# Sparse attention in a five-engine loop: one turn handles four tiles of 128 queries instead of two

### Which function is being tuned?

```python
# sparse: 4 batches, 1024 tokens, 16 heads of 16
scores = jnp.einsum('bhqd,bhkd->bhqk', q, k) / np.sqrt(hd).astype(np.float32)
vals, idx = jax.lax.top_k(scores, 16)
sparse = jnp.zeros_like(flat_scores).at[rows, idx.reshape(-1, 16)].set(vals.reshape(-1, 16)).reshape(scores.shape)
attn = jax.nn.softmax(sparse, axis=-1)
out = jnp.einsum('bhqk,bhkd->bhqd', attn, v)
...
# dense: 4 heads of 64, one key and one value for all
scores = jnp.einsum('bhsd,btd->bhst', Q, Kc) * scale
attn = jax.nn.softmax(scores, axis=-1)
out = jnp.einsum('bhst,btd->bhsd', attn, Vc)
```

### What was edited?

The two tiles of a round become four: 80 units of straight-line code, 2 rounds a batch. The buffers keep their number, so what was indexed by the tile in its round (0 or 1) is now indexed by that modulo 2, and the counts that the semaphores wait for follow the new numbering. The order of the instructions of each engine in time stays as it was.

```diff
-ROUNDS = QT // 2
+AT_ONCE = 4
+ROUNDS = QT // AT_ONCE
...
-        U = 2 * TU
+        U = AT_ONCE * TU
...
         def tile(bi, r, k):
-            return (bi * ROUNDS + r) * 2 + k // TU
+            return (bi * ROUNDS + r) * AT_ONCE + k // TU
...
-            n = (bi * ROUNDS + r) * (U + 2) + k + (k > TU + 3)
+            n = (bi * ROUNDS + r) * (U + AT_ONCE) + k + max(k - 4, 0) // TU
...
-            return (bi * ROUNDS + r) * (U + 2) + (TU + 4 if k < TU else U + 1 if phase == "drain" else U + 1 + 4)
+            n = (bi * ROUNDS + r) * (U + AT_ONCE) + k // TU
+            return n + (U if phase == "drain" else k // TU * TU + TU + 4)
...
-                             accum_out=sums[:, u // TU, u % TU:u % TU + 1]).then_inc(exped, 1)
+                             accum_out=sums[:, u // TU % 2, u % TU:u % TU + 1]).then_inc(exped, 1)
...
-                                o[j][:, u // TU].unsqueeze(1)).then_inc(stored[u // TU], 16)
+                                o[j][:, u // TU % 2].unsqueeze(1)).then_inc(stored[u // TU % 2], 16)
...
-                t, half = tile(bi, r, u), u // TU
+                t, half = tile(bi, r, u), u // TU % 2
...
-                e.wait_ge(stored[half], 32 * (bi * ROUNDS + r + 1))
+                e.wait_ge(stored[half], 32 * ((bi * ROUNDS + r) * (AT_ONCE // 2) + u // TU // 2 + 1))
```

More of the change, by code:

```diff
@@ L555, in tile @@
         def tile(bi, r, k):
-            return (bi * ROUNDS + r) * 2 + k // TU
+            return (bi * ROUNDS + r) * AT_ONCE + k // TU
         def turns_before(bi, r, k, phase):
-            n = (bi * ROUNDS + r) * (U + 2) + k + (k > TU + 3)
+            n = (bi * ROUNDS + r) * (U + AT_ONCE) + k + max(k - 4, 0) // TU
             return n if phase == "first" or k > 3 else n - 1
         def pT_uses(bi, r, k, phase):
-            return (bi * ROUNDS + r) * (U + 2) + (TU + 4 if k < TU else U + 1 if phase == "drain" else U + 1 + 4)
+            n = (bi * ROUNDS + r) * (U + AT_ONCE) + k // TU
+            return n + (U if phase == "drain" else k // TU * TU + TU + 4)
         def sparse_no(bi, r, k):
-            return (bi * ROUNDS + r) * (2 * HEADS0) + k // BLKU * GROUP + k % BLKU
+            return (bi * ROUNDS + r) * (AT_ONCE * HEADS0) + k // BLKU * GROUP + k % BLKU
         @b.sync
@@ L641, in scores @@
                     else:
-                        m = e.matmul(pS[:, u % 2, keys], q[:, h, bass.ds((r * 2 + u // TU) * P, P)], k[:, h, keys],
+                        m = e.matmul(pS[:, u % 2, keys], q[:, h, bass.ds((r * AT_ONCE + u // TU) * P, P)], k[:, h, keys],
                                      start=True, stop=True)
@@ L754, in store @@
                     e.dma_start(scr[f"o{j}"].rearrange("(t p) d -> p t d", p=P)[:, bass.ds(t, 1), :],
-                                o[j][:, u // TU].unsqueeze(1)).then_inc(stored[u // TU], 16)
+                                o[j][:, u // TU % 2].unsqueeze(1)).then_inc(stored[u // TU % 2], 16)
             long_ticks(e, BATCH, ROUNDS, U, [(0, copy), (4, exp), (5, copy_turned), (8, outputs_out), (12, store)])
             for j in range(2):
-                e.wait_ge(stored[j], 32 * (BATCH * ROUNDS + 1))
+                e.wait_ge(stored[j], 32 * (TILES // 2 + 1))
         @b.vector
```

### Where does the old version spend its time?

One profiled execution on the slowest core, in us unless ns is written; L12 is line 12 of the kernel. 1 busy time (PEld: TensorE's weight loads), 2 busy tenths in 40 slices (PEclk: granted clock), 3 DMA queues, 4 the chain that ended last, 5 costly groups with the idle time before them and its releaser, 6 DMA issues. The chain is left out here.

```text
span 3759.6 us, 79294 instructions
## 1 busy us (share of the span) xinstructions
PE 3098.5 (82%) x22624; PEld 2093.4 (56%) x22625; DVE 2922.5 (78%) x5191; ACT 2401.7 (64%) x4110; POOL 2516.9 (67%) x1422
## 2 busy tenths in 40 slices
PE   8788888888878888787888878877989857699899
PEld 5455555555555555555555545545767634588566
DVE  5599999999999999999999999974633345455444
ACT  3388888888888888888888888873434423122111
POOL 3489888998888898889889988874620056800221
PEclk9888788887888887888888888887999978899999
DMA  6900100420010321001140100105522265522332
GB/s 216 226 30 21 38 21 25 78 51 23 24 38 22 61 61 33 22 25 37 38 78 22 37 22 24 37 8 182 177 86 82 73 205 200 176 67 67 127 118 89
DMA packets 233448, 278.84 MB, mean 74 GB/s; under 512 B 29012, under 2 KB 198740, under 8 KB 232788
## 3 DMA queue, kind: packets, MB, share of 16 engines
q1 hardware_dynamic: 202866, 214.31, 19.8%
q0 software_dynamic: 16384, 48.25, 3.7%
q10 hardware_dynamic: 13794, 11.43, 0.9%
HBM read 136.03 MB, written 137.89 MB: 73 GB/s over the span
## 5 line engine op out<-in xcount | busy, mean ns | idle before, releaser
L838 POOL TENSOR_SCALAR at_w<-at_sb,at_m 128x784 f32<-128x784 f32 x512 | 1148.0, 2242 | 225.1 <-DVE at_m L798 199.9
L652 PE MATMUL at_pT<-ident,at_w 128*128 128x128 f32 x5120 | 858.1, 321 | 302.0 <-ACT at_wT L737 269.5
L652 PEld LDWEIGHTS at_pT<-ident,at_w 128*128 128x128 f32 x5120 | 683.9, 164 | 714.0 <-ACT at_wT L737 488.5
L841 POOL TENSOR_TENSOR at_w<-at_w,at_sb 128x784 f32<-128x784 f32 x512 | 949.6, 1855 | 42.7
L715 ACT ACTIVATE at_sb<-at_pS 128x1024 f32<-128x1024 f32 x640 | 670.3, 1048 | 321.2 <-PE at_pS L640 219.8
L737 ACT ACTIVATE at_wT<-at_pT 128x512 f32<-128x512 f32 x1280 | 705.6, 618 | 4.4 <-PE at_pT L652 3.7
L798 DVE MAX8 at_m<-at_cut 128x8 f32<-128x1024 f32 x512 | 628.8, 1228 | 46.7 <-DVE at_cut L793 3.9
L773 DVE MAX8 at_m<-at_sb 128x8 f32<-128x1024 f32 x512 | 620.1, 1211 | 34.6 <-ACT at_sb L715 20.8
L726 ACT ACTIVATE at_w<-at_w,at_negm 128x1024 f32<-128x1024 f32 x512 | 596.9, 1166 | 44.0 <-POOLq L833 21.8
L793 DVE MATCH_REPLACE8 at_cut<-at_m,at_sb 128x1024 f32<-128x1024 f32 x512 | 618.3, 1208 | 0.5 <-issue 0.5
L642 PE MATMUL at_pS<-st_k,st_q 96*128 96x512 bf16 x1024 | 348.7, 426 | 48.1 <-issue 41.8
(11 more groups left out here) (264 smaller groups left out, 3871.6 us busy)
## 6 DMA issues: line engine op xcount, KB each, us to landing
scr_xs<-at_zero SPq DMA_DIRECT2D x28, 1408.0 KB, 6.3
e_xb<-scr_xs SPq DMA_DIRECT2D x144, 128.0 KB, 2.0
scr_ys<-e_yb SPq DMA_DIRECT2D x144, 128.0 KB, 1.7
st_q<-scr_qP SPq DMA_DIRECT2D x96, 128.0 KB, 4.7
st_k<-scr_kP SPq DMA_DIRECT2D x96, 128.0 KB, 6.9
scr_o<-at_o ACTq DMA_DIRECT2D x64, 128.0 KB, 1.8
rt_o<-scr_o SPq DMA_DIRECT2D x16, 512.0 KB, 4.7
e_raw<-in_e_w POOLq DMA_DIRECT2D x16, 512.0 KB, 5.2
```

The lines of the kernel that those rows point to most:

```text
L652: m = e.transpose(pT[:, j, (c % 4) * P:(c % 4 + 1) * P], w[:, u % R, c * P:(c + 1) * P], ident[:])
L838: e.tensor_scalar(w[:, z, CUT:], sb[:, z, CUT:], m8[:, z, TOPK - 1:TOPK], None, ALU.is_ge).then_inc(pmask, 1)
L841: e.tensor_tensor(w[:, z, CUT:], w[:, z, CUT:], sb[:, z, CUT:], ALU.mult).then_inc(pmask, 1)
```

### How long did it take before?

| what | value |
|---|---|
| time, median of 3 runs | 3764.53 us (3759.17 to 3767.21) |
| profiled execution: its own time, its span | 3761.43 us, 3759.6 us |
| VectorE busy in the span | 2922.5 us (78%) |
| VectorE, 460 to 2520 us | 1978.43 us of 2060 (96%) |
| GpSimd, 460 to 2520 us | 1829.68 us (89%) |
| ScalarE, 460 to 2520 us | 1750.44 us (85%) |
| TensorE matmul, 460 to 2520 us | 1687.14 us (82%) |
| TensorE waits on ScalarE's copies of the transposes, same stretch | 231.4 us |

### Did it help?

New time over old: 0.9969, so close to no change.

| | before | after |
|---|---|---|
| median | 3763.11 us (3759.17 to 3770.00, 7 runs) | 3752.39 us (3746.64 to 3754.91, 7 runs) |
| after / before | | 0.9969, 95% interval 0.9957 to 0.998 |
| profiled execution, span | 3759.6 us | 3748.0 us |

The kernel became 10.7 us faster in the median; by the interval, 7.5 to 16 us. The forecast was 3747 us.

A forecast was written before the change was run, and what follows sets the result against it. VectorE was taken to set the pace of the attention stage. From 3764.5 us, eight inner jumps at 2.06 us took 16.5, giving 3748; a little of the follow-on waits made it 3747 us, range 3740 to 3756.

The forecast's parts named there:

- VectorE sets the pace and its arithmetic stays: Attention stage: VectorE is busy for 1978 of 2060 us, more than any other engine; its arithmetic and order stay unchanged.
- Eight inner jumps go, two outer ones stay: Loops of the attention stage: each engine loses eight backward jumps of the inner loop and keeps two of the outer.
- Eight times 2.06 us, 16.5 us, all on the path: VectorE's inner jumps: the four shown cost 2.06 us in the mean, so eight cost 16.5 us, all setting the stage's end.
- A little on top from follow-on waits: End of the sum: a little of the follow-on waits is gained too, taking 3748 to 3747 us.
- The distances between rounds, by which eight jumps are worth 20 us: VectorE's rounds: 145.4 us without a jump, 147.9 with one, 2.5 us more; by that, eight are worth 20 us.
- The other engines' jumps mostly hide behind VectorE: Attention stage: backward jumps of the engines other than VectorE mostly hide behind VectorE; no size given.
- Instructions are fetched about once for each time that they run, so the traffic stays: Instruction queues: 4.84 MB for 79,294 instructions, 61 bytes each, in a loop or out of it; that traffic stays.
- The rival, longer bodies that starve an engine of instructions: Straight-line code: an engine waits once per each of 16 old rounds, 33 us, giving 3781 us; chance of slower 0.05.
- A jump costs about 2 us: VectorE's timeline: at the inner and outer loops' jumps back shown it stands idle for 1.87 to 2.47 us.

### Why was the prediction right in direction and range, and 5 us too fast?

The main cause of the measured outcome: in the attention stage VectorE, which is busy for 96% of it, stood idle for 1.68 to 2.47 us at each of eight backward jumps of the inner loop, 15.5 us in all, and the change takes these jumps out. The stage became 12.5 us shorter (2367.9 to 2355.3 us) and the kernel 10.7 us faster (3763.1 to 3752.4 us). With VectorE's program alone changed the stage became 7.8 us shorter; with all the others changed and VectorE's left, 2.8 us, and all of VectorE's idle times at jumps stayed.

- **VectorE sets the pace and its arithmetic stays.** Right: 2263.0 us busy in the stage after, 2262.8 before.
- **Eight inner jumps go, two outer ones stay.** Right, and seen one by one: the idle times left are 2.12 and 2.06 us at the two outer jumps. With eight tiles to a round, which also has only those two jumps, the stage took 2355.2 us, the same.
- **Eight times 2.06 us, 16.5 us, all on the path.** This is the term that was mis-sized. The mean of four jumps was taken for all, 2.47 us among them; all eight make 15.5 us. And not all of it reached the end of the stage: 12.5 us did. Two waits grew by 4.6 us together: that for the first scores in this one execution (5.3 us against 2.6; in six other kernels 2.6 to 3.8), and that for TensorE's last transposes (16.4 us against 14.5, and 16.5 or 16.6 in two other kernels without inner jumps), so the end of the stage is not VectorE's alone, as the forecast had it. Other waits shrank by some 2 us against that. In the median of the runs it was 10.7 us, with an interval of 7.5 to 16.
- **A little on top from follow-on waits.** There were such waits, 0.87 and 1.42 us a few units behind the first inner jump, and they are gone; the longer waits at the ends of the stage outweighed them. The sum's end, 3747 us, was 1 us below the sum of its own terms and counted from a median of 3764.5 us; the same kernel's median over seven runs was 3763.1. It came out at 3752.4, inside of 3740 to 3756.
- **The distances between rounds, by which eight jumps are worth 20 us.** Too much. Both distances are typical of the kernel before: the six rounds with a jump that can be timed took 146.9 to 149.8 us. But rounds do not all come down to 145.4 us once the jumps are gone: in the changed kernel two tiles took 145.7 us without a jump (584.8 us from one outer jump to the next, less the stop of 2.06, for eight tiles). And the distances say nothing of the two ends of the stage, which took 4.6 us back.
- **The other engines' jumps mostly hide behind VectorE.** Mostly, but not fully: TensorE stood still for 41.8 us at ten jumps before and for 7.3 us at two after. Taking the others' jumps away alone gave 2.8 us of the stage, taking VectorE's alone 7.8, both 12.5. When VectorE doesn't stop and TensorE still does, VectorE runs out of copied scores (7.3 us of such waits between 200 and 2500 us against 1.9 after the full change), and its masking instruction takes 3.5 us longer in all (253.9 against 250.4 us), mostly right behind the others' outer jumps. The second of these is most of the 4.7 us by which that kernel's stage is longer, and its cause is open.
- **Instructions are fetched about once for each time that they run, so the traffic stays.** Wrong. It fell from 4.84 to 4.24 MB, by 0.60 MB, while 2,071 fewer instructions at 61 bytes account for 0.13 MB. The average of 61 bytes hid that jumps back over two tiles' code bring fetches beyond what is run. The forecast of the time did not use this step.
- **The rival, longer bodies that starve an engine of instructions.** Did not happen: with eight tiles to a round, 160 units of straight-line code, the stage took 2355.2 us against 2355.3 with 80 units. Only the stops at the two outer jumps were longer, 4.31 and 3.26 us, for a reason that is not known.
- **A jump costs about 2 us.** Right for these jumps and wrong as a rule. With 32 more jumps over a few instructions the stage took 2354.5 us against 2355.3. With VectorE in rounds of one tile, 18 inner jumps were free, and six, in another copy of the same body, stopped it for 3.7 to 4.1 us each. At those six its instruction queue moved 3 or 4 packets around the jump, at the free ones 0 to 2: the stop goes with fetches, not with the jump as such. That kernel was 9.6 us slower than the same with rounds of two tiles.

The Trainium skill, "Runtime: NRT & Kernel Launch", section "Instruction fetch mechanics", says that instructions are prefetched in sequence, and that a taken branch whose target isn't in the current window of two pages forces a fetch of the target page before work goes on. The trace agrees: VectorE has no such stops in straight-line code, 32 short jumps cost nothing that shows (stage 2354.5 us against 2355.3), the eight long ones cost 1.68 to 2.47 us, and the jumps over one tile's code that cost are those with 3 or 4 packets fetched around them. No run here measured the size of that window.

### What carries over to other kernels?

Look for idle time that comes back once per turn of a loop on the engine that sets the pace, most of it marked as issue: it times the number of turns is what a longer body can give, here 8 x 1.9 us of 3763. Here 12.5 of 15.5 us reached the end of the stage. Change the body of all engines that feed the busy one too: with VectorE's alone changed it was 7.8. And measure a jump before counting on it, as one whose target needs no fetch gives nothing back. When a total moves by 0.3%, compare the changed stage from its first to its last instruction; here it repeated to 0.8 us over three kernels with the same long jumps while the untouched rest moved by 6.5.

### What did the runs show of the hardware that was not expected?

- The cost of a backward jump is not that of the branch: 32 short ones on VectorE cost nothing that shows (stage 2354.5 us against 2355.3), while jumps over two tiles' code cost VectorE 1.68 to 2.47 us, and ten of them TensorE about 4 us each (41.8 us).
- One body of one tile's code was free to repeat in one place (18 jumps, no idle time over 0.8 us at them) and cost 2.8 to 3.2 us at its first MAX8 and 0.9 to 1.1 us a little later in another, six times in a row. In the 5 us around the jump VectorE's queue moved 3 or 4 packets each of the six times and 0 to 2 at the free ones.
- With VectorE's program alone in rounds of four tiles, VectorE's masking instruction took up to 1.81 us, for 0.49 in the mean, right behind the others' outer jumps, where GpSimd had stood still for 3.4 and 3.6 us, though VectorE itself did not jump there. The cause is open.
- Jumps back over two tiles' code go with fetches beyond what is run: eight jumps an engine less took 0.60 MB off 4.84 MB, where 2,071 instructions less at 61 bytes are 0.13 MB. The packets on the two queues are of two sizes: 3.06 MB in 187 is 16.4 KB each, 1.78 MB in 217 is 8.2 KB each. The Trainium skill, "Runtime: NRT & Kernel Launch", section "Instruction fetch mechanics", has refills of 16 KiB blocks for every engine; the first queue's packets agree with it and the second's do not, with half of that, and they also come singly (one at 973 us in the kernel with VectorE in rounds of one, and no other from 969 to 977).
